# A graph-attention layer: its epilogue moved from GpSimd to ScalarE and VectorE, and a unit's complement placed behind the next unit's comparisons

### Which function is being tuned?

```python
# x: (8192, 128) f32, adj: (8192, 8192) int32 of 0 and 1, W: (128, 128), a: (256, 1)
Wh = x @ W
e = (Wh @ a[:128, 0])[:, None] + (Wh @ a[128:, 0])[None, :]
e = where(e > 0, e, 0.2 * e)
e = where(adj > 0, e, -9e15)
h_prime = softmax(e, axis=1) @ Wh
y = x + elu(h_prime)
out = (y - mean(y)) / sqrt(var(y) + 1e-5)      # along the rows
```

### What does the change do?

The elementwise steps of the epilogue leave GpSimd, which keeps one power (the inverse root). ScalarE takes both `pos` sums out of PSUM in one instruction for each block of 128 rows, does the two Relu parts of ELU from `fill` with the scale folded in, and the last scale and shift. VectorE adds the parts, fills, joins ELU, adds the residual and works out variance and shift. VectorE's `split` becomes `compare` and `complement`, with the complement of a unit issued after the comparisons of the next one. There are four `edge` slabs in place of two, the two new ones in space that the setup used, for which ScalarE waits once before its first group. The inner loops of VectorE's group are written out, but for those of the first group. TensorE's next group waits for ScalarE's reading of PSUM (`part_ready`) in place of VectorE's (`mix_ready`). The last group uses the same epilogue as the others.

```diff
-        edge = [x_edge[:, :].bitcast(F16)[:, k * SLAB:(k + 1) * SLAB] for k in range(EB)]
+        edge = [x_edge[:, :].bitcast(F16)[:, k * SLAB:(k + 1) * SLAB] for k in range(2)]
+        edge += [late_edges[:, k * SLAB:(k + 1) * SLAB] for k in range(ER - 2)]
...
 # GpSimd
-            def epilogue(g):
...
-                chain(tt(fill[:, :, :], mean_wh[:, :].unsqueeze(1).broadcast_to(full), rows(empty[:, :]), ALU.mult))
-                chain(tt(fill[:, :, :], fill[:, :, :], mix[:, :, 0:D], ALU.add))
...
-                tt(h[:, :, :], h[:, :, :], x_res[:, :, :], ALU.add).then_inc(res_ready, 1)
...
+            def inverse_root(g):
                 pool.wait_ge(mv_ready, g + 1)
+                nc.gpsimd.tensor_tensor(rstd[:, :], veps[:, :], half_down[:, 0:1].broadcast_to([P, RB]), ALU.pow
+                                        ).then_inc(rstd_ready, 1)
...
 # ScalarE
                 if not first:
-                    act.wait_ge(neg_ready, SU * (n - EB + 1))
-                nc.scalar.copy(edge[k % EB], psT[k % 2][:, :]).then_inc(edge_ready, 1)
+                    act.wait_ge(neg_ready, SU * (n - ER + 1))
+                nc.scalar.copy(edge[k % ER], psT[k % 2][:, :]).then_inc(edge_ready, 1)
...
-                    for part, k, factor in ((neg_part, 2, beta), (rest_part, 1, alpha)):
-                        nc.scalar.activation(part[:, r, :], acc[r][:, k * C1:(k + 1) * C1], ACT.Copy,
-                                             scale=factor[:, bass.ds(g * RB + r, 1)]).then_inc(part_ready, 1)
+                    nc.scalar.activation(pos_parts[:, r], acc[r][:, 0:2 * C1].rearrange("p (k w) -> p k w", k=2), ACT.Copy,
+                                         scale=alpha[:, bass.ds(g * RB + r, 1)]).then_inc(part_ready, 1)
+                    nc.scalar.activation(neg_part[:, r, :], acc[r][:, 2 * C1:3 * C1], ACT.Copy,
+                                         scale=beta[:, bass.ds(g * RB + r, 1)]).then_inc(part_ready, 1)
...
             def elu(g):
...
+                for r in range(RB):
+                    act.wait_ge(fill_ready, RB * g + r + 1)
+                    nc.scalar.activation(h[:, r, :], fill[:, r, :], ACT.Relu, scale=neg_rscale[:, r:r + 1]
+                                         ).then_inc(elu_parts, 1)
+                    nc.scalar.activation(hpos[:, r, :], fill[:, r, :], ACT.Relu, scale=rscale[:, r:r + 1]
+                                         ).then_inc(elu_parts, 1)
+                act.wait_ge(elu_parts, (2 * RB + 1) * g + 2 * RB)
+                nc.scalar.activation(h[:, :, :], h[:, :, :], ACT.Exp, scale=-1.0).then_inc(elu_parts, 1)
...
             def store(g):
...
+                for r in range(RB):
+                    nc.scalar.activation(y_out[:, r, :], h[:, r, :], ACT.Identity, bias=shift[:, r:r + 1],
+                                         scale=rstd[:, r:r + 1]).then_inc(y_ready, 1)
...
 # VectorE
+            def complement(n, u, k):
+
                 dve.wait_ge(pos_ready, UC * n + UC)
+                e = edge[k][:, (u % SU) * UW:(u % SU + 1) * UW]
                 nc.vector.tensor_tensor(neg[u], pos[u], e, ALU.is_lt).then_inc(neg_ready, 1)
...
-                for r in blocks:
-                    dve.wait_ge(part_ready, 2 * (RB * g + r) + 2)
-                    nc.vector.scalar_tensor_tensor(mix[:, r, :], acc[r][:, 0:C1], alpha[:, bass.ds(g * RB + r, 1)],
-                                                   neg_part[:, r, :], ALU.mult, ALU.add).then_inc(mix_ready, 1)
+                dve.wait_ge(part_ready, 2 * RB * g + 2 * RB)
+                nc.vector.tensor_tensor(mix[:, :, :], pos_parts[:, :, 0, :], pos_parts[:, :, 1, :], ALU.add
+                                        ).then_inc(half_sum, 1)
...
+            def fills(g):
+                for r in range(RB):
+                    nc.vector.scalar_tensor_tensor(fill[:, r, :], mean_wh[:, :], empty[:, r:r + 1], mix[:, r, 0:D],
+                                                   ALU.mult, ALU.add).then_inc(fill_ready, 1)
+
+            def scales(g):
+                dve.wait_ge(inverse_ready, g + 1)
+                nc.vector.tensor_scalar(rscale[:, :], rden[:, :], wh_max[:, 0:1], None, ALU.mult).then_inc(scale_ready, 1)
+                nc.vector.tensor_scalar(neg_rscale[:, :], rden[:, :], wh_max[:, 0:1], -1.0, ALU.mult, ALU.mult
+                                        ).then_inc(scale_ready, 1)
+
+            def join_elu(g):
+                dve.wait_ge(elu_parts, (2 * RB + 1) * (g + 1))
+                nc.vector.scalar_tensor_tensor(h[:, :, :], h[:, :, :], -1.0, hpos[:, :, :], ALU.add, ALU.add
+                                               ).then_inc(elu_joined, 1)
+
+            def residual(g):
...
+                nc.vector.tensor_tensor(h[:, :, :], h[:, :, :], x_res[:, :, :], ALU.add).then_inc(res_ready, 1)
...
+            def variance(g):
+                dve.wait_ge(mv_step, RB * g + RB)
+                nc.vector.tensor_scalar(veps[:, :], mv[:, :, 1], LN_EPS, None, ALU.add).then_inc(mv_ready, 1)
+
+            def shifts(g):
+                dve.wait_ge(rstd_ready, g + 1)
+                nc.vector.scalar_tensor_tensor(shift[:, :], mv[:, :, 0], -1.0, rstd[:, :], ALU.mult, ALU.mult
+                                               ).then_inc(shift_ready, 1)
+
+            def body(g, b, half, first=False, after=None):
+
+                at = 2 * b + half
                 for u in range(UB):
-                    split((g, g * SLABS + b * EB + u // SU), g * UNITS + b * UB + u, b * (UC * UB) + UC * u, u, first)
+                    k = half * EB + u // SU
+                    n = g * UNITS + at * UB + u
+                    compare((g, g * SLABS + at * EB + u // SU), n, at * (UC * UB) + UC * u, u, k, first)
+                    if not (first and u == 0):
+                        complement(n - 1, (u - 1) % UB, (k - (u % SU == 0)) % ER)
                     if after and u in after:
-                        after[u]()
+                        for part in after[u]:
+                            part(g - 1)
...
-                with dve.Fori(1, 4) as b:
-                    body(g, b, False)
...
+                body(g, 0, 0, after={1: (combine,), 2: (total,), 3: (total_done, guard)})
+                body(g, 0, 1, after={0: (invert,), 1: (scales, fills)})
+                bodies(g, 1)
+                body(g, 2, 0, after={0: (join_elu,), 1: (residual,), 2: (statistics,), 3: (stats_done,)})
+                body(g, 2, 1, after={0: (aggregate,), 1: (variance,), 3: (shifts,)})
+                bodies(g, 3)
...
 # TensorE
-                        pe.wait_ge(mix_ready, taken + r)
+                        pe.wait_ge(part_ready, 2 * (taken + r))
```

More of the change, by code:

```diff
@@ L49, in gat_kernel @@
     EB = UB // SU
+    ER = 4
     C1 = D + 1
@@ L89, in gat_kernel @@
         neg_all = halves[:, EB * SLAB:2 * EB * SLAB]
+        late_edges = halves[:, 2 * EB * SLAB:(2 * EB + ER - 2) * SLAB]
         UW = UC * GROUP
@@ L129, in gat_kernel @@
                   for b in range(VB)]
[L130 to L137, removed]
+        assert 3 * RB * C1 + 5 * GROUP <= VB * 2 * SC * C1
+        pos_parts = scratch[:, 0:2 * RB * C1].rearrange("p (r k w) -> p r k w", k=2, w=C1)
+        neg_part = scratch[:, 2 * RB * C1:3 * RB * C1].rearrange("p (r w) -> p r w", w=C1)
+        wide = scratch[:, 3 * RB * C1:]
+        x_res, fill, h, hpos, y_out = (
+            wide[:, k * GROUP:(k + 1) * GROUP].rearrange("p (r d) -> p r d", d=D) for k in range(5))
+        mix = sb("mix", [P, RB, C1], F32)
         empty = sb("empty", [P, RB], F32)
@@ L141, in gat_kernel @@
         rscale = sb("rscale", [P, RB], F32)
+        neg_rscale = sb("neg_rscale", [P, RB], F32)
+        shift = sb("shift", [P, RB], F32)
         bn = sb("bn", [P, RB, 6], F32)
         mv = sb("mv", [P, RB, 2], F32)
-        numbers = sb("numbers", [P, 3], F32)
+        half_down = sb("half_down", [P, 1], F32)
         veps = sb("veps", [P, RB], F32)
@@ L203, in gat_kernel @@
         mix_ready = sem("mix_ready")
+        half_sum = sem("half_sum")
         total_ready = sem("total_ready")
+        scale_ready = sem("scale_ready")
+        fill_ready = sem("fill_ready")
+        elu_joined = sem("elu_joined")
+        shift_ready = sem("shift_ready")
         den_ready = sem("den_ready")
         inverse_ready = sem("inverse_ready")
-        h_ready = sem("h_ready")
         elu_parts = sem("elu_parts")
@@ L212, in gat_kernel @@
         last_step = sem("last_step")
+        mv_step = sem("mv_step")
         mv_ready = sem("mv_ready")
@@ L277, in _ @@
             nc.gpsimd.memset(edge_bias[:, :], -EDGE_GAIN / 2).then_inc(consts_ready, 1)
-            for k, value in enumerate((-1.0, LN_EPS, -0.5)):
-                ins = nc.gpsimd.memset(numbers[:, k:k + 1], value)
-            ins.then_inc(consts_ready, 1)
+            nc.gpsimd.memset(half_down[:, :], -0.5).then_inc(consts_ready, 1)
             pool.wait_ge(pmax_in, 3)
@@ L301, in _ @@
                 full_values(o, False)
```

(183 more changed lines are left out.)

4 lines of the change are left out of this document (removed).

### What did one profiled run look like?

The page is one execution under the profiler, slowest core; times in us unless marked ns, Lnnn a source line. Parts: engine busy times, 40 slices in busy tenths (PEclk is TensorE's granted clock), DMA queues, the critical chain, the costliest instruction groups (busy, mean ns, idle before and its releaser), DMA issues.

```text
span 1344.1 us, 45269 instructions
## 1 busy us (share of the span) xinstructions
PE 1235.9 (92%) x16771; PEld 1164.8 (87%) x16771; DVE 1261.3 (94%) x1912; ACT 1062.1 (79%) x774; POOL 253.1 (19%) x204
## 2 busy tenths in 40 slices
PE   8539999999999999999999999999999999999995
PEld 8539989888998988889898988989898899989884
DVE  4799999999999999999999999999999999999997
ACT  6468878878887787888788788878878887878873
POOL 0660021121202121120212112021211211121120
PEclk9859999999999999999999999999999999999997
DMA  6337777778677777768787777877777786777750
GB/s 175 109 101 224 237 217 221 220 222 241 202 233 218 226 226 217 236 209 230 208 235 214 227 225 218 236 214 228 220 229 225 208 247 200 235 218 221 224 162 17
DMA packets 160962, 281.33 MB, mean 209 GB/s; under 512 B 5168, under 2 KB 29872, under 8 KB 160944
## 3 DMA queue, kind: packets, MB, share of 16 engines
q1 hardware_dynamic: 143616, 272.65, 68.7%
q10 hardware_dynamic: 17328, 8.46, 2.1%
HBM read 276.89 MB, written 4.19 MB: 209 GB/s over the span
## 4 chain that ended last, share of the span: by engine, by line
DVE 38%; PE 37%; issue 16%; DVEq 4%; POOL 2%; ACT 2%; ACTq 1%; DMA 0%; POOLq 0%
DVE shared L650 31%; PE acc L904 15%; PE acc L901 14%; PE psT L884 6%; DVE shared L654 4%; POOL scratch L295 2%; DVEq L650 1%; PE acc L830 1%; DVE bn L678 1%; DVEq L653 1%; ACT rest_part L458 1%; DVE scratch L664 1%; DVEq L646 1%; DVEq L700 1%; PE psT L818 1%
## 5 line engine op out<-in xcount | busy, mean ns | idle before, releaser
L901 PE MATMUL acc<-values,shared 128*128 (+1 forms) x4096 | 964.9, 273 | 50.7 <-DVE shared L654 50.7
L904 PE MATMUL acc<-values,shared 128*128 (+1 forms) x8192 | 971.0, 222 | 0.0
L904 PEld LDWEIGHTS acc<-values,shared 128*128 128x128 f16 x8192 | 798.6, 98 | 60.3 <-issue 3.2
L650 DVE SCALAR_TENSOR_TENSOR shared<-s_row,neg_t,x_edge 128x512 f16<-128x512 f16 (+1 forms) x1024 | 793.0, 815 | 20.7 <-ACT x_edge L429 10.3
L429 ACT COPY x_edge<-psT 128x2048 f16<-128x2048 f16 x256 | 477.9, 1867 | 222.3 <-PE psT L884 179.7
L413 ACT ACTIVATE mask<-slabs,edge_bias 128x2048 f16<-128x2048 int32 x256 | 515.3, 2013 | 0.0
L901 PEld LDWEIGHTS acc<-values,shared 128*128 128x128 f16 x4096 | 402.6, 98 | 60.5 <-issue 60.5
L654 DVE TENSOR_TENSOR shared<-shared,x_edge 128x1024 f16<-128x1024 f16 x512 | 379.6, 741 | 17.5
L884 PE MATMUL psT<-ident_h,mask 128*128 128x128 f16 x4096 | 308.7, 220 | 36.1 <-ACT mask L413 36.1
L884 PEld LDWEIGHTS psT<-ident_h,mask 128*128 128x128 f16 x4096 | 252.1, 98 | 36.7 <-ACT mask L413 26.4
L327 POOL TENSOR_TENSOR scratch<-mean_wh,empty 128x512 f32<-128x512 f32 x15 | 15.6, 1039 | 577.3 <-DVE rden L673 577.3
(11 more groups left out here) (84 smaller groups left out, 335.8 us busy)
## 6 DMA issues: line engine op xcount, KB each, us to landing
slabs<-in_adj_dram SPq DMA_DIRECT2D x256, 1024.0 KB, 5.3
x_edge<-in_x_dram SPq DMA_DIRECT2D x16, 256.0 KB, 2.9
scratch<-in_x_dram ACTq DMA_DIRECT2D x16, 256.0 KB, 3.4
out_dram<-scratch ACTq DMA_DIRECT2D x15, 256.0 KB, 5.1
out_dram<-scratch ACTq DMA_DIRECT2D x2, 128.0 KB, 1.9
w_in<-in_L_gnn_W_dram ACTq DMA_DIRECT2D x1, 64.0 KB, 3.2
a_in<-in_L_gnn_a_dram ACTq DMA_DIRECT2D x1, 1.0 KB, 4.3
```

The lines of the kernel that those rows point to most:

```text
L650: nc.vector.scalar_tensor_tensor(pos[u][:, at], s_row[:, bass.ds(g[0] * GROUP, GROUP)], neg_t[:, bass.ds(c0 + c, 1)], e[:, at], ALU.is_le, ...
L901: mm(acc[r][:, 0:2 * C1], mask_of[0], values_of[:, :, 0:2, :], start=start, stop=False, skip_group_check=True)
L904: ins = mm(acc[r][:, 2 * C1:3 * C1], mask_of[1], values_of[:, :, k, :], start=False, stop=stop and k == 3, skip_group_check=True)
```

### How fast was the old version?

| | before |
|---|---|
| time, median of 3 runs (lowest to highest) | 1347.67 us (1347.1 to 1347.8) |
| time of the profiled execution | not listed apart from the three runs |
| span of the profiled execution | 1344.1 us |
| busy: TensorE matmul / weight load | 1235.9 us (92%) / 1164.8 us (87%) |
| busy: VectorE | 1261.3 us (94%) |
| busy: ScalarE | 1062.1 us (79%) |
| busy: GpSimd | 253.1 us (19%) |

### What was expected?

The prediction took VectorE to bound the groups: 56 + 23 + 9 - 42 made 46 us less, counted as 40 because VectorE and TensorE would wait for each other, giving 1308 us, with a range of 1288 to 1336 us.

### What happened to the run time?

New time over old: 1.0275, so slower.

The changed kernel takes 1384.22 us (median of 4 runs, 1383.9 to 1384.5) against 1347.38 us before (median of 4, 1345.92 to 1347.8). The ratio is 1.0275, with a 95% interval of 1.026 to 1.0289: slower by 37 us, where 1308 us was forecast. The profiled execution took 1383.9 us, with a span of 1381.8 us.

What follows compares the result with a forecast made beforehand.

Steps and rivals of the forecast that it cites:

- written-out loops: VectorE's inner loops: some seven turns a group written out, at 0.22 us each, 23 us saved over 15 groups.
- work added to VectorE: Epilogue on VectorE: half sum, ELU join, residual and four small instructions add 2.8 us a group, 42 us over 15.
- waits for PSUM gone: VectorE's waits for the blocks out of PSUM, 9.6 us, mostly go; counted as 9 us saved.
- The overlap: VectorE: a complement issued behind the next unit's comparisons overlaps them, saving about 0.11 us a unit, 56 us over 512.
- VectorE bounds the groups.: VectorE, busy 94% of the span, sets the pace; TensorE, at 92%, waits 50.7 us in all for the complement.
- GpSimd is off the path.: GpSimd's work was claimed not to be on the path that sets the time; no size given.
- The gain on VectorE, 46 us: Sum of the terms on VectorE: 56 + 23 + 9 - 42, or 46 us less.
- the limit of 50.7 us by TensorE's waits: TensorE's waits for the complement, 50.7 us, were claimed to set the limit of the gain.
- The other side: VectorE: overlap doesn't come, and the added 42 us stand against only the loops' 23 us: about 1367 us; slower at 0.11.
- The rival: Load theory, from the experiments: the epilogue's work on ScalarE delays the edges, whatever VectorE's order; 1375 us or above; no chance given.

### Why was the prediction wrong?

The measured outcome has one main cause: placing a unit's complement behind the next unit's comparisons. With that alone put back, the changed kernel took 1298.79 us in place of 1384.22, 3.5% less than the kernel before (1346.05 us in the same runs). The rest of the change is a gain of 47 us, and the order takes 85 us back. Term by term, in us (minus is faster):

| part of the change | priced in the prediction | measured |
|---|---|---|
| complement behind the next unit's comparisons | -56 | +85.4 (+75.1 with the epilogue on GpSimd) |
| written-out loops | -23 | -7.1, together with the four edge slabs |
| epilogue moved: work added to VectorE, and waits for PSUM gone | +42 and -9 | -40.1 |
| all, against the kernel before | -46, counted as -40 | +36.8 |

**The overlap, priced at 56 us of gain: the step that failed.** The prediction counted what the new order saves on VectorE, 0.11 us a unit. That saving came: a unit's comparisons follow each other after 1.94 us in place of 2.06, and VectorE's busy and idle time around the complements is 56.6 us less than with the order put back. But the complement is what TensorE waits for, and the sum had no term for its coming later. A unit's complement used to end some 0.7 us after its comparisons. Behind the next unit's comparisons it ends at least two comparisons (1.4 us) later, in a place without a wait 2.5 us after its own comparisons, and where those belong to a new slab, after ScalarE's copy of the new edges too: in one place 4.6 us after its own comparisons. TensorE works only four units behind its own transposes, and between the transposes and the product lie ScalarE's copy, the comparisons and the complement. When the complement came late, TensorE stood still, its next transposes came late, so did the next edges, and VectorE waited in turn: 162 us in all for edges, against 19.5 us with the order put back. TensorE's wait for complements was 50.7 us before, 77.6 us after the change and 9.2 us with the order put back. With only the first complement of each slab delayed, and none behind a wait for the next slab, the kernel took 1334.97 us, so 36 of the 85 us are plain added latency; the other 49 us belong to the second one.

**"VectorE bounds the groups."** Not where nothing disturbs it. In 18 us of the kernel before without a GpSimd step TensorE was busy without a gap and set the pace, a slab every 4.56 us, so that the 16 slabs of a group would take 73.0 us. A group took 77.7 us before, 79.7 us after the change and 74.3 us with the order put back (from the starts of one GpSimd step in two successive groups, in the middle of each trace). VectorE's 94% busy held time in which its instructions were held up beside GpSimd's (below).

**"GpSimd is off the path."** Wrong, in the change's favour. With the complement behind its own comparisons in both, and four edge slabs and written-out loops in both, moving the epilogue off GpSimd took the kernel from 1338.91 to 1298.79 us, 40.1 us less, although VectorE and ScalarE got more instructions. TensorE's wait fell from 45.0 to 9.2 us. VectorE's comparisons and complements took 100.5 us less (1175.0 to 1074.5 us), and its busy time fell by 75.9 us (1260.3 to 1184.4) where the prediction let the moved work add 42. The trace of the kernel before pointed to this already. TensorE waited five times for a complement in one group, four of which are:

```profile
642.61 0.28 PE L901 MATMUL acc<-values,shared 128*128 x1 [1.57 <-DVE shared L654]
...
645.42 0.28 PE L901 MATMUL acc<-values,shared 128*128 x1 [0.28 <-DVE shared L654]
...
659.70 0.28 PE L901 MATMUL acc<-values,shared 128*128 x1 [0.35 <-DVE shared L654]
...
681.95 0.27 PE L901 MATMUL acc<-values,shared 128*128 x1 [0.60 <-DVE shared L654]
```

The fifth, of 0.64 us, ends at 662.87. GpSimd's steps of that group run from 638.53 to 643.33, from 655.89 to 660.67 and from 676.07 to 681.02, so each wait falls beside such steps or ends within 2.2 us of them. The five make 3.44 us; 15 groups like this one would make 51.6 us, about the 50.7 us that were counted. ScalarE's part of the ELU lies near two of them as well, but in the kernel with the order put back, where ScalarE does more of it and GpSimd none, one wait of 0.64 us a group is left.

**The gain on VectorE, 46 us, and the limit of 50.7 us by TensorE's waits.** The limit was sound: with the order put back the kernel is 47 us faster than before, and TensorE's wait is nearly gone. The gain counted under it was not, for the waits were to be filled by a faster VectorE, while the change lengthened the way that each unit takes to TensorE. That 1298.79 us lies in the range forecast for the whole change is luck: it is the time of a kernel without the overlap, and the terms that the prediction had for such a kernel add up to a slower one. Its small term for waits on blocks out of PSUM, 9.6 us that should mostly go, failed too: they are 34.9 us after the change and 30.3 us with the order put back.

**The other side.** The prediction's way to a slower time, 1367 us, was that the overlap would not come. It came, and the time was longer still; and without it the kernel took 1298.79 us, 68 us less than 1367. The rival, that ScalarE's added work alone cost the time, fell as well: with the order put back ScalarE's busy time is 1110.3 us against 1112.2, and the time is 85 us less. Its work is what starts many of the delays (a scaling of 1.64 us stood ahead of the edges in the instance of 4.6 us); the order lets them reach TensorE.

### What carries over to other kernels?

An instruction moved behind other work to fill an engine's pipeline must be judged by who waits for its result: in this ring of engines a saving of 0.11 us a unit on VectorE was worth nothing against each unit's result coming 1.4 us later or more, and the order cost 85 us. Before placing it, follow the result to its consumer and see what the instructions put ahead of it may wait for; work that stands between should be what nobody waits for. Whether a ring of more than four units would have borne the later complement was not tried. And read a high busy share together with the lengths of single instructions: here a pair of comparisons that was held up counted as busy for 2.87 us in place of 1.41. Where the engine that others wait for stands still, look at what ran beside the wait, on every engine.

### What did the runs show of the hardware?

VectorE's instructions are held up beside GpSimd's. In the timelines of the kernel before, GpSimd's first epilogue steps, and two pairs of VectorE's comparisons, the first beside them and the second after GpSimd's last step there had ended (720.98):

```profile
716.19 1.04 POOL L327 TENSOR_TENSOR scratch<-mean_wh,empty 128x512 f32<-128x512 f32 x1 [35.17 <-DVE rden L673]
717.31 1.50 POOL L328 TENSOR_TENSOR scratch<-scratch 128x512 f32<-128x512 f32 x1
```

```profile
716.49 2.87 DVE L650 SCALAR_TENSOR_TENSOR shared<-s_row,neg_t,x_edge 128x512 f16<-128x512 f16 x2 [0.39 <-issue]
...
722.84 1.41 DVE L650 SCALAR_TENSOR_TENSOR shared<-s_row,neg_t,x_edge 128x512 f16<-128x512 f16 x2
```

The pair took 2.87 us beside GpSimd and 1.41 us with GpSimd idle. With four edge slabs, written-out loops and each complement behind its own comparisons, the comparisons and complements were busy 410.8 + 371.8 + 200.8 + 191.6 = 1175.0 us with the epilogue on GpSimd, and 360.5 + 359.7 + 177.2 + 177.1 = 1074.5 us with it moved, 100.5 us less for the same instructions. In the two kernels of the experiments that kept the epilogue on GpSimd, the comparisons on the two added edge slabs averaged 843 and 862 ns and those on the other two 767 and 746 ns, against 744 to 746 ns where it was moved. The page "SBUF — State Buffer" of the Trainium skill says, under "Who interferes with whom", that a VectorE instruction with two SBUF inputs contends with a GpSimd instruction that reads SBUF; by that rule the comparisons, which read `s_row` and `edge`, should be held up there, and the traces agree, with 2.87 us against 1.41. How much of the 40.1 us that the moved epilogue brings comes from this alone was not tried, since the move also changed which instructions there are.
